# Half a contraction set ahead of one field's transposes, and the first MLP input behind layer 2, in a DLRM tower kernel

**Profile.** The page is one execution under the profiler, slowest core; times in us unless marked ns, Lnnn a source line. Parts: engine busy times, 40 slices in busy tenths (PEclk is TensorE's granted clock), DMA queues, the critical chain, the costliest instruction groups (busy, mean ns, idle before and its releaser), DMA issues.

```text
span 60.8 us, 829 instructions; the slowest of 8 cores (59.7 to 60.8 us)
## 1 busy us (share of the span) xinstructions
PE 44.1 (73%) x297; PEld 17.1 (28%) x297; DVE 41.9 (69%) x61; ACT 25.7 (42%) x75; POOL 39.3 (65%) x39
## 2 busy tenths in 40 slices
PE   0000186448548999699999999999979999894940
PEld 0000142113114124133323243365362322223800
DVE  2000016879999999969999999733999699943040
ACT  5301068553826060097034200001499979965000
POOL 1288778877887799999999994000799199800000
PEclk9999999999999999999999999999995579999999
DMA  0066524453444332693000000000000000000000
GB/s 0 5 126 117 140 86 100 108 138 86 94 124 127 86 97 76 124 422 130 0 0 0 0 0 0 0 11 0 0 5 0 0 5 0 0 0 0 0 0 0
DMA packets 1240, 3.36 MB, mean 55 GB/s; under 512 B 450, under 2 KB 596, under 8 KB 1236
## 3 DMA queue, kind: packets, MB, share of 16 engines
q0 software_dynamic: 768, 2.10, 13.9%
q1 hardware_dynamic: 468, 1.21, 6.6%
HBM read 3.30 MB, written 0.00 MB: 54 GB/s over the span
## 4 chain that ended last, share of the span: by engine, by line
PE 44%; ACT 17%; POOL 16%; DMA 8%; issue 7%; DVE 4%; DVEq 0%; ACTq 0%
PE work_bank L336 29%; POOL X L228 16%; ACT X L266 8%; ACT XT L266 8%; DMA X<-in_tbl,ids_sb 6%; PE turn_bank L312 4%; PE turn_bank L427 3%; PE turn_bank L353 3%; DMA ids_sb<-in_ids 3%; PE turn_bank L367 1%; PE turn_bank L361 1%; PE work_bank L423 1%; DVE squares L489 1%; DVE XT L206 1%; DVE X L206 1%
## 5 line engine op out<-in xcount | busy, mean ns | idle before, releaser
L452 DVE TENSOR_TENSOR vec_pairs<-turn_bank,XT 128x1792 f32<-128x1792 f32 (+8 forms) x17 | 27.1, 1642 | 9.4 <-ACT XT L253 8.8
L228 POOL DMA_INDIRECT X<-in_tbl,ids_sb x16 | 15.4, 960 | 6.3 <-issue 4.0
L312 PE MATMUL turn_bank<-early_sb,X 128*128 128x128 f32 x32 | 9.0, 405 | 12.0 <-DMA X<-in_tbl,ids_sb 11.7
L336 PE MATMUL work_bank<-vec_pairs,early_sb 128*32 128x512 f32 (+1 forms) x116 | 14.4, 561 | 0.6 <-issue 0.6
L234 POOL TENSOR_TENSOR pool_pairs<-XT 128x1280 f32<-128x1280 f32 (+3 forms) x5 | 14.5, 2928 | 0.1
L253 ACT ACTIVATE XT<-turn_bank 128x256 f32<-128x256 f32 x16 | 5.9, 382 | 12.1 <-issue 5.1
L312 PEld LDWEIGHTS turn_bank<-early_sb,X 128*128 128x128 f32 x32 | 4.4, 190 | 17.6 <-issue 9.4
L367 PE MATMUL turn_bank<-filler 128*128 128x512 bf16 x27 | 9.0, 457 | 0.4
L206 POOL TENSOR_TENSOR X<-z,proj_pool 128x256 f32<-128x256 f32 (+1 forms) x6 | 4.4, 760 | 5.7 <-DVE z L469 5.7
L336 PEld LDWEIGHTS work_bank<-vec_pairs,early_sb 128*32 128x32 f32 x116 | 4.0, 116 | 7.1 <-issue 6.9
L266 ACT ACTIVATE X<-X,late_sb 128x256 f32<-128x256 f32 x10 | 5.0, 496 | 1.2 <-DVE X L206 1.2
(11 more groups left out here) (63 smaller groups left out, 33.6 us busy)
## 6 DMA issues: line engine op xcount, KB each, us to landing
late_sb<-in_late SPq DMA_DIRECT2D x1, 978.0 KB
X<-in_tbl,ids_sb POOLq DMA_INDIRECT x16, 4.0
early_sb<-in_early SPq DMA_DIRECT2D x1, 184.5 KB, 2.7
ids_sb<-in_ids SPq DMA_DIRECT2D x1, 8.0 KB, 1.6
b_sb<-in_b SPq DMA_DIRECT2D x1, 1.0 KB
mlp_in<-in_dense_t SPq DMA_DIRECT2D x1, 8.0 KB, 4.2
out_y<-y_row SPq DMA_DIRECT2D x1, 0.5 KB
```

Of the source, the lines that this page charges most:

```text
L228: pool.indirect_dma_start(X[:, f, :], None, tables[f][:, :], bass.IndirectOffsetOnAxis(ap=ids_sb[:, f:f + 1], axis=0)).then_inc(gathered[f ...
L312: last = pe.transpose(turn_bank[f % TB][:, P * h:P * h + P], X[:, f, P * h:P * h + P], ident)
L336: last = pe.matmul(work_bank[CHAIN_BANK[c]][32 * j:32 * j + 32, 0:P * n], weights[:, h, :], src[:, slot:slot + n, P * h:P * h + P], start= ...
L452: vec.tensor_tensor(vec_pairs[:, at:at + n, :], turn_bank[k % TB][:, None, 0:HB].to_broadcast([P, n, HB]), XT[:, j:j + n, :], ALU.mult).th ...
```

**Starting point.**

| what | value |
|---|---|
| time, median of 3 runs | 62.74 us (62.72 to 62.79) |
| the profiled execution, time | 62.6 us |
| its span, slowest core (core 1) | 60.8 us (cores 59.7 to 60.8) |
| TensorE (PE) matmuls busy | 44.1 us, 73% |
| VectorE (DVE) busy | 41.9 us, 69% |
| GpSimd (POOL) busy | 39.3 us, 65% |
| ScalarE (ACT) busy | 25.7 us, 42% |
| chain that ended last | PE 44%, ACT 17%, POOL 16%, DMA 8% |
| granted TensorE clock, mean by core | 0.943 to 1.000 |

**Reference program.**

```python
e = jnp.stack([tbl_f[ids[:, f]] for f in range(16)], axis=1)      # (1024, 16, 256)
xk = e
for i in range(3):
    z = jnp.einsum('bfe,bge->bfge', e, xk).reshape(B, 256, 256)
    z = jnp.swapaxes(z, 1, 2)
    z = jnp.einsum('bcl,oc->bol', z, Ws[i]) + bs[i][None, :, None]
    z = jnp.sum(jax.nn.relu(z), axis=-1)                            # (B, 16)
    outs.append(z)
    xk = jnp.broadcast_to(z[:, :, None], (B, 16, 256))
h = jnp.concatenate([z1, z2, z3, dense_ctx], axis=1)                # (1024, 64)
h = jnp.maximum(h @ W_top1 + b_top1, 0.0)
h = jnp.maximum(h @ W_top2 + b_top2, 0.0)
y = h @ W_top3
```

**Change tried.** Three edits. TensorE's program now transposes fields 0 to 10, contracts half 0 of set V0, transposes field 11, and contracts half 1 of V0; before, it transposed field 11 and then contracted all of V0. ScalarE's copy of the transposed z1 into the MLP's input stands behind all ten of its sums of layer 2 instead of behind the first two. TensorE's matmuls of the MLP with that input stand behind nine waits for ScalarE's sums, each with one or two fillers; before, the fillers began with the wait for the fourth sum, behind those matmuls.

```diff
@@ -287,10 +287,9 @@
             act.activation(partial[:, :], sum_bank[:, 0:P], ACT.Copy).then_inc(sums_copied, 1)
 
             act.wait_ge(late_in, 32)
-            sum_terms(0, ACT_SUMS[:2])
+            sum_terms(0, ACT_SUMS)
             act.wait_ge(z_turned, 1)
             act.activation(mlp_in[0:O, :], zT_ps[0:O, 0:P], ACT.Copy).then_inc(zT_copied, 1)
-            sum_terms(0, ACT_SUMS[2:])
             sum_terms(1, ACT_SUMS)
 
             act.wait_ge(z_turned, 2)
@@ -312,11 +311,11 @@
                     last = pe.transpose(turn_bank[f % TB][:, P * h:P * h + P], X[:, f, P * h:P * h + P], ident)
                 last.then_inc(turned, 1)
 
-            def contract(s):
+            def contract(s, halves=range(H)):
 
                 c = next(i for i, chain in enumerate(CHAINS) if s in chain)
                 n, groups, half = SETS[s]
-                first, final = s == CHAINS[c][0], s == CHAINS[c][-1]
+                first, final = s == CHAINS[c][0], s == CHAINS[c][-1] and halves[-1] == H - 1
                 if first and c - 2 in CLIPPED:
                     pe.wait_ge(clip_summed, CLIPPED.index(c - 2) + 1)
                 elif first and c - 2 == DIAG_CHAIN:
@@ -330,7 +329,7 @@
                     elif need:
                         pe.wait_ge(squared, F // 2)
                 weights = WT[:, :, 0:32] if half == HIGH else WT[:, :, 16:48]
-                for h in range(H):
+                for h in halves:
                     for j, (kind, slot) in enumerate(groups):
                         src = {"v": vec_pairs, "p": pool_pairs, "d": squares}[kind]
                         last = pe.matmul(work_bank[CHAIN_BANK[c]][32 * j:32 * j + 32, 0:P * n], weights[:, h, :],
@@ -368,9 +367,11 @@
 
             pe.wait_ge(early_in, 16)
             pe.wait_ge(filler_set, 1)
-            for f in range(12):
+            for f in range(11):
                 turn(f)
-            contract(V0)
+            contract(V0, [0])
+            turn(11)
+            contract(V0, [1])
             turn(12)
             turn(13)
             contract(V1)
@@ -403,12 +404,14 @@
             pe.wait_ge(z1_ready, 1)
             pe.matmul(zT_ps[0:O, 0:P], z[:, 0:O], ident, start=True, stop=True).then_inc(z_turned, 1)
             fill(sum_bank, 3)
+            for done in range(1, len(ACT_SUMS)):
+                pe.wait_ge(z_of_act, done)
+                fill(sum_bank, 1 + done % 2)
             pe.wait_ge(zT_copied, 1)
             pe.wait_ge(dense_in, 16)
             for c in range(C1):
                 pe.matmul(hidden1_ps[c], w1_a[:, c, :], mlp_in[:, :], start=True, stop=False)
-
-            for done in range(4, 2 * len(ACT_SUMS)):
+            for done in range(len(ACT_SUMS) + 2, 2 * len(ACT_SUMS)):
                 pe.wait_ge(z_of_act, done)
                 fill(sum_bank, 1 + done % 2)
```

**Estimate beforehand.** The prediction took TensorE to set the end of the pair stage, with ScalarE's sums of layers 2 and 3 behind it. 62.74 - 0.15 (split) - 0.15 (z1's copy) = 62.44 us, given as 62.4 us, range 61.8 to 62.8 us.

**After the run.** New time over old: 1.0356, so slower.

The changed kernel takes 64.95 us (median; 64.83 to 65.69), the kernel before 62.73 us: a ratio of 1.0356 with a 95% interval of 1.0291 to 1.0421. The forecast was 62.4 us. Some executions are longer whatever the kernel, so the ratios are of the fast ones alone; with GpSimd's first products taken from field 10 three of the six were slow (63.3 to 63.6 us, the traced one among them), and 62.4 us is the median of the other three.

What follows compares the result with a forecast made beforehand.

Steps and rivals of the forecast that it cites:

- The step that failed: Pair stage, TensorE: half a set put into the wait for field 11 gains 0 to 0.5 us a core, 0.15 us taken.
- more where TensorE gets fast earlier: Pair stage: where steady work starting earlier makes TensorE fast earlier, a core gains up to 1.1 us.
- The second part: Layer 2: moving z1's copy out of ScalarE's chain saves 0.15 us; the copy hides in a 0.49 us wait.
- The strongest way to the other side: Layer 2: half clock, fillers and moved MLP pile up, z's last transposes wait some 0.35 us; 62.9 us. Slower by over 0.2%: 0.13.

**Why the prediction was wrong.**

**The main cause.** The changed kernel took 64.95 us against 62.73 us because, on the four cores of one die, TensorE's signal that field 11 is transposed came 3.3 to 4.6 us late, and GpSimd's pair products wait for the copy that this signal releases. On core 1 the transposes ended at 21.33 us, the semaphore was raised at 25.93 us, ScalarE's copy began at 25.96 us, and GpSimd started at 26.43 us in the place of 22.16 us. Its 14.5 us of pair products then ended last, and TensorE was through with the pair stage at 43.88 us in the place of 41.37 us: of the 4.3 us, 1.8 us went into the slack that GpSimd had, and 2.5 us came through. Less 0.15 us given back in layer 2, that makes the 2.3 us by which core 1's span grew, from 60.8 to 63.1 us. With the split of V0 (the first contraction set, half of it ahead of field 11's transposes) alone, and the MLP part as before, the kernel took 65.08 us. With the whole change, but GpSimd's first two products taken from field 10, it took 62.4 us, with ScalarE's copy of field 11 still at 25.76 us on core 1.

**The step that failed: half of V0 ahead of field 11's transposes takes no work from TensorE and fills a hole, so it gains 0 to 0.5 us a core, 0.15 us in the sum.** With it alone the four cores of one die averaged 62.81 us against 60.40 us, 2.4 us more. The step failed by what it left out. It priced TensorE's own time and put at nothing the wait of ScalarE and GpSimd for the transposes that it moved back by a half set. A look at GpSimd's slack alone would have found the move harmless: on core 5 of the changed kernel the copy came at 21.18 us, and GpSimd, busy with its gathers until 22 us, started at 22.20 us as before. What it had to see as well is that a signal isn't always there when the work is done. The trace of the kernel before had that: on core 1 ScalarE's copies of fields 12 and 13 started at 25.86 us, 2.6 us behind the end of their transposes at 23.29 us, released by nothing that the profile could name ("remote"), and on core 5 in step with them. Field 11 itself was copied 1.6 us behind its transposes on core 1. It stood at the start of that stretch, and the change pushed it in. Where no signal was held, the step was right in kind: with the split alone the cores of the other die averaged 59.51 us against 60.11 us, 0.6 us less, somewhat over the 0 to 0.5 us forecast. The prediction had left room for more where TensorE gets fast earlier, and core 5 shows that: V0's sixteen matmuls took 1.93 and 1.06 us in the place of 3.64 us.

The Trainium skill ("Perfetto Trace Analysis", Tensor Engine Instruction) says that TensorE's end time in a profile is an estimate, and that the semaphore's update and its spreading come behind it, outside the reported window. The traces agree: behind the same pair of transposes the waiting copy came 0.03 us later on core 5 and 4.63 us later on core 1.

**The second part, z1's copy behind layer 2, was to take 0.15 us out of ScalarE's chain.** Right in the chain: ScalarE's sums of layer 2 took 5.08 us in the place of 5.23 us, and the copy hid in the wait for layer 3's first product. Its worth in the time couldn't be shown: with this part alone the ratio was 1.0009 (0.9975 to 1.0044).

**The strongest way to the other side was to be a half clock in layer 2 with the fillers piling up, 62.9 us.** It didn't happen: the granted clock of core 1 was 1.00 from 46 to 50 us. The real way wasn't in layer 2 but in the pair stage, and the kernel lost 2.2 us in the place of the 0.2 us of that case.

**What holds the signal.** It isn't TensorE's work behind the transposes: with a wait for the copy put directly behind them, TensorE stood for 5.13 us on core 1, the copy came at 25.73 us all the same, and the kernel took 68.31 us. It isn't the moment alone: with TensorE idle ahead of the transposes they were copied within 0.05 us on all eight cores, both at 20.9 us on one chip and at 23.7 us on another. With matmuls directly ahead of them the hold was long: half of V0 brought it on all four cores of the die, and four fillers on zeros in its place on two of four, with 65.00 us. But such matmuls aren't needed for a shorter one: with only transposes ahead, field 11's signal was 1.6 us late on core 1 of the kernel before, and 0.9 us late on core 3 with the MLP part of the change alone. And it takes the last gathers: with those of fields 12 to 15 left out, and the load behind them put off, no signal was late and the kernel took 62.33 us.

**What stays open** is which path between TensorE and the semaphore is blocked, why a die's four cores have it and the other four don't, whether the gathers' packets or GpSimd's issuing of them bring it, what ends it, and whether the recording of the trace has a part in it.

**What to carry to other kernels.**

Before moving an engine's work back, list who waits for its result and how much slack that consumer has on the slowest core, not only what the move does to the engine itself. Then look in the trace, on a core of each die, at how long behind the producer's end the consumer really starts: a gap of microseconds, above all one with no named releaser, is a price that anything moved next to it may have to pay. And let the first consumer of a stage with little slack (here GpSimd, with 1.8 us) depend on data that is ready early: with GpSimd's first two products taken from field 10, the same late signal cost nothing.

**What the hardware did that was not expected.**

TensorE's semaphore signals can be held for 4 us while its later matmuls go on, and several then come together: in the changed kernel on core 1 the signals for fields 11, 12 and 13, whose transposes ended at 21.3, 23.1 and 23.3 us, came at 25.93, 26.04 and 26.09 us. Towards the end of the hold TensorE itself was held up: on core 1 its second contraction set took 3.70 us, and 1.93 us on core 5, and with the split alone TensorE was idle on core 3 for 0.87 us between two matmuls of that set, where its program has no wait. ScalarE's signals weren't held in that stretch: in the kernel before, on core 1, GpSimd started at 22.16 us on ScalarE's copy of field 11, made at 21.33 us and through at 21.71 us.

It is a matter of a die, not of a core number: in the kernel before, the changed kernel and five experiments, cores 0 to 3 were the ones concerned; with fillers ahead of field 11, on another chip, cores 4 to 7. These are the cores for which the trace holds 128 to 165 landings of DMA in the place of 325, so those whose events are partly missing, and the cores with the fewest landings had the longest holds. That suggests that the recording of events and TensorE's signals compete for one way out. This is a guess; no run here had the recording off. If it is right, some of the loss of 2.2 us may come from recording the runs.

The Trainium skill ("NOTIFIC — the notification-queue block", 7.1, Overflow: three behaviours, one of which stalls the engine) says that the block which writes event records holds work back inside rather than lose a record there, and that its count of such stalls would tell of an engine throttled by it. TensorE's held signals and its pause in the middle of a set would fit that, and no run here shows it.
